# A perceiver block in one kernel: the context products of the rest tiles in two passes instead of three, with a transfer between partitions for the second copy of the numerators

## The chip, the cores and the metric

The kernel runs on one core of one Trainium2 chip, as one launch. The metric is the device time of the whole launch in microseconds (us), the median of the runs. TensorE (PE in the profile), VectorE (DVE), ScalarE (ACT), GpSimd (POOL) and SyncE (SP, which issues most transfers) each run their own list of instructions in order and wait for each other by semaphores.

## What is computed

The block is a cross attention of 8 x 64 queries to 8 x 1601 context rows, then a causal self attention, then a gated feed-forward with ternary weights. The change lies in the cross attention:

```python
q = rmsnorm((layernorm(x) @ Wq).reshape(8, 64, 16, 128), gq)
k = rmsnorm((ctx @ Wk).reshape(8, 1601, 16, 128), gk)
v = (ctx @ Wv).reshape(8, 1601, 16, 128)
attn = softmax(einsum("bqhd,bkhd->bhqk", q, k) / sqrt(128))
x = x + einsum("bhqk,bkhd->bqhd", attn, v).reshape(8, 64, 2048) @ Wo
```

## The kernel before

All large products are in float32 made of rounded halves: an operand is kept as `hi` (rounded to the matmul's type) and `lo = x - hi`, and `products` (L35 to L38) issues three matmuls for one product, hi*hi (L36), lo of one side (L37) and lo of the other (L38). ScalarE makes the `hi`, VectorE the `lo` (`low_part`, L42).

**Tiles.** The 1601 context rows of a batch are 13 tiles of 128 rows: 12 whole ones and a **rest tile**, which holds 65 rows: 64 "own" rows in one half of the partitions (which half alternates with the batch's parity) and the single last row, in the other half, among the last rows of the other batches of that parity. `left_mask` puts out all rows that don't count (their numerators become 0). 8 batches give 104 tiles and 104 **steps** s; `t` is the tile's place in its batch (0 to 12). The rest tile is the 13th tile (t = 12) of batches 0, 1, 2, 4 and 6 and t = 10 of batches 3 and 5 (t = 5 of batch 7).

**One step** on TensorE has up to 48 matmuls of 512 columns: four banks of keys (`key_bank`, 6 matmuls each, for tile s), two halves of scores of tile s - 1, and the **weighted context** of an earlier tile in two parts (`weighted_context`, 6 each). The order is keys 0, scores, keys 1, scores, keys 2, context part 0, keys 3, context part 1. Key bank 2 of a step may start only once ScalarE has squared bank 0 of the same step, since they share a PSUM bank; bank 0 waits likewise for the squares of bank 2 of the step before, called `sq` (L1874).

**The softmax** runs 14 steps behind: the maximum of a batch must be known before a tile's `exp`. A tile in this second half is called a **slot**: slot u is worked on in step u + 14 and its context products come in step u + 15. VectorE does for a step: `ring - col_max` (L1271), the lower numerators `p_lo`, the running sum, the scaling of the scores (L1239, or L1244 for a rest tile), the running maximum (L1262), `cT_lo`, in some steps a ternary round for the feed-forward's weights (rows `w_q`), the sum of squares `k_sum` and `k_mean`, and `cn_lo`, the lower part of the context tile. ScalarE does the squares (L1880), `exp` (L1900), `p_hi`, `cn_hi`, and the logarithm and exponential that guess 1/rms from `k_mean` (`k_log`, `k_rstd`); its squares of the next step stand behind that guess.

**A batch end** is the step with t = 0 in which GpSimd does two all-reduces over the partitions: the batch's maxima (`col_max`, L2270), as soon as VectorE's last L1262 is done, and then the sums of the batch before (`col_sum`, L2277). VectorE meanwhile makes `k_mean`, `cn_lo`, `p_lo` and then the first L1271 of the new batch, which needs the new maxima. ScalarE goes on with that slot's `exp`, the logarithm of the sums (L1923), its exponential (L1927), and only then `sq` of that step; VectorE then refines the reciprocal (L1315). There are seven such steps, called E2 to E8 here: E2 to E7 are the steps with t = 0 of batches 2 to 7 (at about 336, 479, 615, 758, 894 and 1036 us of the trace), E8 (1132 us) is a step of batch 7, in which some steps carry two slots. The slot of a batch end is a rest tile at E2, E3, E4, E6 and E8 (those of batches 0, 1, 2, 4, 6); at E5 and E7 it is a whole tile, and the rest tiles of batches 3 and 5 have their context products one step before E5 and E7 respectively. The steps of an odd batch have ternary rounds at t = 3, 4, 5, 6 in a row, those of an even one at 3, 5, 6.

`fq_raw` (4 KiB a partition) takes the folded queries of the coming batches, two loads for each, issued by SP.

## Time and profile before

| | us |
|---|---|
| median of 3 runs | 1445.12 (1445.11 to 1445.13) |
| the profiled execution | 1445.53 |
| its span | 1443.6 |
| TensorE busy | 1428.5 (99%), 6925 matmuls |
| VectorE busy | 1239.7 (86%) |
| ScalarE busy | 992.6 (69%) |
| GpSimd busy | 149.2 (10%) |
| cross attention's tile steps | about 85 to 1200 us of the span |

TensorE's granted clock is full in every slice. A row of the timeline gives the start, the duration, the engine and line, the output and inputs with their shapes; what stands in square brackets at the end is the idle time of the engine before it and what ended it. Matmuls overlap in the records: each lasts 0.39 us and the next starts 0.23 us after it, so their rate is read from the starts. In the same way a VectorE row's duration has some 0.08 us that overlap the next row.

### The profile page before, as it was taken

To read this page: it belongs to the slowest core of one execution; us is meant where nothing else is said; L and a number is where in the kernel's file an instruction comes from. 1 tells how busy PE (TensorE), PEld (TensorE's weight loads), DVE (VectorE), ACT (ScalarE), POOL (GpSimd) and SP (SyncE) were. 2 spreads that over 40 slices of the span, in tenths; PEclk is the share of its full clock that TensorE was granted. 3 is DMA by queue.
4 is the path that set the end of the run, shared out by engine and by line. 5 is a ranking of instruction groups with operands and counts; after the bars stand their busy time and mean duration, and the time that the engine had idled before them with its cause. 6 is when DMAs were issued, how large, how long until landed. Compare 5 with 4: busy or idle time off the path is not lost.

```text
span 1443.6 us, 22391 instructions
## 1 busy us (share of the span) xinstructions
PE 1428.5 (99%) x6925; PEld 1176.1 (81%) x6925; DVE 1239.7 (86%) x1997; ACT 992.6 (69%) x3681; POOL 149.2 (10%) x114
## 2 busy tenths in 40 slices
PE   9999999999999999999999999999999999999999
PEld 7778888888888888888888888888887887888887
DVE  8756888999999999999999999998899899877644
ACT  5676777776777678677777776777676666656432
POOL 2210000002000200020002002000200210011342
PEclk9999999999999999999999999999999999999999
DMA  6542332322232233212321331122211034631000
GB/s 204 179 136 85 100 96 63 92 77 73 78 92 78 70 98 93 74 55 84 103 68 58 106 103 52 63 70 59 70 59 45 19 107 145 237 152 70 25 1 30
DMA packets 105622, 125.17 MB, mean 87 GB/s; under 512 B 10912, under 2 KB 80288, under 8 KB 104352
## 3 DMA queue, kind: packets, MB, share of 16 engines
q1 hardware_dynamic: 98208, 116.40, 26.0%
q10 hardware_dynamic: 7296, 7.34, 1.5%
q8 instruction: 56, 0.92, 0.2%
q14 instruction: 62, 0.51, 0.1%
HBM read 101.59 MB, written 22.12 MB: 86 GB/s over the span
## 4 chain that ended last, share of the span: by engine, by line
PE 81%; DVE 14%; issue 3%; ACT 2%; DMA 0%; POOL 0%; DVEq 0%; ACTq 0%
PE ps L36 25%; PE ps L38 24%; PE ps L37 24%; DVE ring L1271 3%; DVE p_lo L42 2%; PE ps L994 2%; PE ps L995 2%; PE ps L1013 1%; PE ps L1014 1%; DVE ring L1239 1%; ACT ps L1880 1%; DVE k_sum L1196 0%; ACT recip L1923 0%; DVE wq_lo L42 0%; DVE q_rstd L1151 0%
## 5 line engine op out<-in xcount | busy, mean ns | idle before, releaser
L1880 ACT ACTIVATE ps<-ps 128x128 f32<-128x128 f32 x1212 | 316.6, 261 | 118.9 <-PE ps L38 117.2
L36 PE MATMUL ps<-wk_hi,cT_hi 128*128 128x512 f32 x808 | 315.8, 391 | 1.4 <-ACT sq L1874 0.5
L38 PE MATMUL ps<-wk_hi,cT_lo 128*128 128x512 f32 x808 | 314.5, 389 | 0.0
L37 PE MATMUL ps<-wk_lo,cT_hi 128*128 128x512 f32 x808 | 314.4, 389 | 0.0
L1880 ACT ACTIVATION_READ_ACCUMULATOR ps<-ps 128x1 f32 x1212 | 224.5, 185 | 0.0
L36 PEld LDWEIGHTS ps<-wk_hi,cT_hi 128*128 128x128 f32 x808 | 151.7, 188 | 37.1 <-issue 3.4
L38 PEld LDWEIGHTS ps<-wk_hi,cT_lo 128*128 128x128 f32 x808 | 151.7, 188 | 31.7
L37 PEld LDWEIGHTS ps<-wk_lo,cT_hi 128*128 128x128 f32 x808 | 151.7, 188 | 31.1
L36 PE MATMUL ps<-fq_hi,cT_hi 128*128 128x512 f32 x416 | 161.9, 389 | 0.0
L38 PE MATMUL ps<-fq_hi,cT_lo 128*128 128x512 f32 x416 | 161.9, 389 | 0.0
L37 PE MATMUL ps<-fq_lo,cT_hi 128*128 128x512 f32 x416 | 161.8, 389 | 0.0
L36 PE MATMUL ps<-p_hi,cn_hi 128*128 128x512 f32 x400 | 156.0, 390 | 0.6 <-DVE p_lo L42 0.6
L37 PE MATMUL ps<-p_lo,cn_hi 128*128 128x512 f32 x400 | 155.7, 389 | 0.0
L38 PE MATMUL ps<-p_hi,cn_lo 128*128 128x512 f32 x400 | 155.6, 389 | 0.0
L1271 DVE TENSOR_TENSOR ring<-ring,col_max 128x1024 f32<-128x1024 f32 x99 | 143.7, 1455 | 1.4 <-POOL col_max L2270 1.4
L1239 DVE TENSOR_TENSOR ring<-ps,k_rstd 128x1024 f32<-128x1024 f32 x96 | 117.3, 1221 | 27.6 <-PE ps L38 25.0
L42 DVE TENSOR_TENSOR p_lo<-ring,p_hi 128x1024 fp32r<-128x1024 f32 x104 | 135.4, 1303 | 0.0
L1900 ACT ACTIVATE ring<-ring 128x1024 f32<-128x1024 f32 x104 | 109.4, 1052 | 37.8 <-DVE ring L1271 37.6
L2270 POOL PARTITION_ALL_REDUCE col_max<-run_max x8 | 26.6, 3322 | 975.5 <-DVE run_max L1262 975.5
L1907 ACT CAST p_hi<-ring 128x1024 fp32r<-128x1024 f32 x104 | 108.5, 1043 | 8.7 <-PE ps L38 8.7
L1262 DVE TENSOR_TENSOR run_max<-run_max,ring 128x1024 f32<-128x1024 f32 x88 | 107.8, 1225 | 3.0
L1305 DVE TENSOR_TENSOR run_sum<-run_sum,ring 128x1024 f32<-128x1024 f32 x83 | 101.3, 1221 | 2.9 <-ACT ring L1900 2.4
(253 smaller groups left out, 2626.9 us busy)
## 6 DMA issues: line engine op xcount, KB each, us to landing
cT_raw<-in_ctxT SPq DMA_DIRECT2D x96, 128.0 KB, 2.7
cn_raw<-in_ctx SPq DMA_DIRECT2D x96, 128.0 KB, 2.3
row_raw<-in_wgu SPq DMA_DIRECT2D x32, 256.0 KB, 2.8
w_raw<-in_wguT SPq DMA_DIRECT2D x32, 256.0 KB, 2.7
qk_scratch<-folded ACTq DMA_DIRECT2D x8, 896.0 KB, 4.2
fq_raw<-qk_scratch SPq DMA_DIRECT2D x14, 512.0 KB, 3.9
pc_scratch<-pc_out SPq DMA_DIRECT2D x7, 1024.0 KB, 4.2
pc_raw<-pc_scratch SPq DMA_DIRECT2D x8, 896.0 KB, 8.4
```

The costliest lines, as they stand in the source:

```text
L36: pe.matmul(dst, l_hi, r_hi, start=first, stop=False)
L37: pe.matmul(dst, l_hi, r_lo, start=False, stop=False)
L38: return pe.matmul(dst, l_lo, r_hi, start=False, stop=last)
L42: return dve.tensor_tensor(lo, src, hi.bitcast(F32), ALU.subtract)
L994: pe.matmul(bank(bk)[:, toks], wt[:, blk, k, ws], zT_hi[:, k, toks], start=k == 0, stop=False)
L1239: dve.tensor_tensor(dst, raw, rstd, ALU.mult).then_inc(scaled, 1)
L1262: dve.tensor_tensor(run_max[0:n], run_max[0:n], ring_slot(s), ALU.max).then_inc(maxed, 1)
L1271: dve.tensor_tensor(ring_slot(u), ring_slot(u), top_of[0:n], ALU.subtract).then_inc(shifted, 1)
L1305: dve.tensor_tensor(run_sum[0:n], run_sum[0:n], ring_slot(u), ALU.add).then_inc(summed, 1)
L1880: done = act.activation(head, head, ACT.Square, accum_out=k_sum[:, i, g * GH + h:g * GH + h + 1])
L1900: act.activation(ring_slot(u), ring_slot(u), ACT.Exp).then_inc(exped, 1)
L1907: act.copy(numerators(u)[0], ring_slot(u)).then_inc(p_hi_done, 1)
```

## The change

**The two passes.** Only half of a rest tile's partitions hold own rows, and the other half holds one row that counts. The changed kernel uses the idle half: for the rest tiles of batches 0 to 6 (`STACKED`) the lower context of the own rows is put in the other half (`hi[own]` and `raw[own]` feed `lo[single]`), opposite a second copy of their upper numerators (`rest_twice`). One matmul then makes what took two. The single row is laid in three times (rows of `rest` at `single`, `single + 4`, `single + 32`) with signs (`turn_sign`, `rest_part`, `whole_row`) so that its own lower parts come out too. The running sum counts it once (`counted`).

**The copies.** ScalarE writes `rest_twice[own]` (64 x 1024) and `cn_lo[own]` (64 x 256); SP issues a transfer of 64 x 1024 floats (256 KB) from the own half to the other half, in its queue of loads; TensorE waits for both. `rest_twice` lies on `fq_raw`, so the first load of a batch's queries moves from t = 7 two batches ahead to t = 3 of the batch before.

**Order.** Where the rest tile ends its batch (batches 0, 1, 2, 4, 6), `cn_lo` and `p_lo` of its slot go ahead of `k_mean` on VectorE, its `cn_hi` goes ahead of the squares of bank 3 on ScalarE, and GpSimd's all-reduce of the sums waits for `p_lo` and `k_mean`. In every step whose slot has t = 0, `sq` goes ahead of the `exp`. Other semaphores are merged (`mask_done`, `causal_sum`) with no change of order.

```diff
@@ weighted_context (PE)
+                if v in STACKED:
+                    pe.wait_ge(own_copied, 2 * b + 1)
+                    pe.wait_ge(doubled, 16 * (b + 1))
+                    for half in range(2):
+                        hh, dst = slice(half * BANK, (half + 1) * BANK), bank(first + c2 * 2 + half)
+                        pe.matmul(dst, c_lo[:, cc], rest_twice[:, hh], start=False, stop=False)
+                        done = pe.matmul(dst, c_hi[:, cc], lo[:, hh], start=False, stop=t == TT - 1)
+                    done.then_inc(av_mm, 1)
+                    return
@@ low_cn (DVE)
+                if s in STACKED:
+                    b, (parity, own, single) = tiles[s][0], own_rows(s)
+                    low_part(dve, lo[single], cn_raw[own, i % 3], hi[own]).then_inc(rest_split, 1)
+                    dve.wait_ge(rest_split, b + 1)
+                    dve.wait_ge(own_copied, 2 * (b + 1))
+                    dve.scalar_tensor_tensor(out=hi[single], in0=cn_raw[single, i % 3], scalar=rest_part[single, parity:parity + 1],
+                                             in1=hi[single].bitcast(F32), op0=ALU.mult, op1=ALU.add).then_inc(cn_lo_done, 1)
+                    return
@@ the steps (DVE)
-                    if u > 0:
+                    if u > 0 and not ends_batch(u - 1):
                         numerator_lo(u - 1)
...
+                ending = [u for u in last if ends_batch(u)]
+                if s in key_of:
+                    key_whole(s)
+                for u in ending:
+                    low_cn(u)
+                    numerator_lo(u)
                 if s in key_of:
                     key_mean(s)
@@ high_cn, rest_own and the steps (ACT)
+                    act.activation(hi, cn_raw[:, i % 3], ACT.Copy, scale=turn_sign[:, parity:parity + 1]).then_inc(cn_hi_done, 1)
+                    act.copy(lo[own], cn_raw[own, i % 3]).then_inc(own_copied, 1)
...
+                act.copy(rest_twice[own], ring_slot(u)[own]).then_inc(own_copied, 1)
...
+                starts = [u for u in slots[:1] if tiles[u][1] == 0]
+                for u in starts:
+                    key_square(s, 2)
+                    exponential(u)
...
+                        if u in STACKED:
+                            rest_own(u)
                         numerator_hi(u)
+                        if ends_batch(u):
+                            high_cn(u)
@@ the steps (POOL)
+                        if ends_batch(u):
+                            pool.wait_ge(p_lo_done, u + 1)
+                            if s in key_of:
+                                pool.wait_ge(k_var, key_of[s] + 1)
                         pool.partition_all_reduce(col_sum[:], run_sum[:], P,
@@ the steps (SP)
-                if tiles[s][1] == FQ_STEPS[1] and tiles[s][0] + 2 < B:
-                    load_fq(tiles[s][0] + 2, 0)
+                if tiles[s][1] == FQ_STEPS[0] - 1 and 0 < tiles[s][0] < B - 1:
+                    if tiles[s][0] > 1:
+                        sp.wait_ge(av_mm, KC * (rest_tile[tiles[s][0] - 2] + 1))
+                    load_fq(tiles[s][0] + 1, 0)
+                for u in steps[s][-1:]:
+                    if u in STACKED:
+                        parity, own, single = own_rows(u)
+                        sp.wait_ge(own_copied, 2 * tiles[u][0] + 1)
+                        sp.dma_start(rest_twice[single].bitcast(F32), rest_twice[own].bitcast(F32)).then_inc(doubled, 16)
```

TensorE, one of the two parts of a rest tile's context (six rows before, four now; `cn` is the context tile, `p` the numerators):

```order
L36 MATMUL ps<-p_hi,cn_hi 128x512
L37 MATMUL ps<-p_lo,cn_hi 128x512
L38 MATMUL ps<-p_hi,cn_lo 128x512
L36 MATMUL ps<-p_hi,cn_hi 128x512
L37 MATMUL ps<-p_lo,cn_hi 128x512
L38 MATMUL ps<-p_hi,cn_lo 128x512
```

```order
L719 MATMUL ps<-rest_twice,cn_lo 128x512
L720 MATMUL ps<-p_lo,cn_hi 128x512
L719 MATMUL ps<-rest_twice,cn_lo 128x512
L720 MATMUL ps<-p_lo,cn_hi 128x512
```

Two matmuls of each part are gone.

VectorE at the batch end E2, from the last running maximum to the first subtraction of the new maxima, before and then now:

```order
L1262 TENSOR_TENSOR run_max<-run_max,ring 128x1024
L42 TENSOR_TENSOR cT_lo<-cT_raw,cT_hi 128x256
L1196 TENSOR_REDUCE k_sum<-sq 128x4
L1200 TENSOR_SCALAR k_mean<-k_sum 128x16
L42 TENSOR_TENSOR cn_lo<-cn_raw,cn_hi 128x256
L42 TENSOR_TENSOR p_lo<-ring,p_hi 128x1024
L1271 TENSOR_TENSOR ring<-ring,col_max 128x1024
```

```order
L1299 TENSOR_TENSOR run_max<-run_max,ring 128x1024
L42 TENSOR_TENSOR cT_lo<-cT_raw,cT_hi 128x256
L1229 TENSOR_REDUCE k_sum<-sq 128x4
L42 TENSOR_TENSOR cn_lo<-cn_raw,cn_hi 64x256
L1215 SCALAR_TENSOR_TENSOR cn_hi<-cn_raw,rest_marks,cn_hi 64x256
L1331 SCALAR_TENSOR_TENSOR p_lo<-ring,rest_marks,p_hi 128x1024
L1237 TENSOR_SCALAR k_mean<-k_sum 128x16
L1308 TENSOR_TENSOR ring<-ring,col_max 128x1024
```

`k_mean` now stands behind `cn_lo`, a new row and `p_lo`, directly ahead of the subtraction.

ScalarE one step later, from the squares to the upper numerators, before and then now:

```order
L1880 ACTIVATE ps,k_sum<-ps 128x128 x8
L1777 CAST cT_hi<-cT_raw 128x256
L1900 ACTIVATE ring<-ring 128x1024
L1923 ACTIVATE recip<-col_sum 128x1024
L1927 ACTIVATE recip<-recip 128x1024
L1874 ACTIVATE sq<-ps 128x512
L1907 CAST p_hi<-ring 128x1024
```

```order
L1938 ACTIVATE ps,k_sum<-ps 128x128 x8
L1830 CAST cT_hi<-cT_raw 128x256
L1932 ACTIVATE sq<-ps 128x512
L1958 ACTIVATE ring<-ring 128x1024
L1988 ACTIVATE recip<-col_sum 128x1024
L1992 ACTIVATE recip<-recip 128x1024
L1965 CAST p_hi<-ring 128x1024
```

`sq` stands ahead of the three long operations instead of behind them.

## Rows read from the trace of the kernel before

**Rows 1.** Busy times of each engine (x instructions) from 500 to 600 us.

```profile
500.00:600.00 100.00, 100.00 (x441) 82.13 (x440) 97.29 (x162) 73.29 (x296) 0.00 (x0) 1.00 0.31 95
```

**Rows 2.** Timeline of TensorE at the first key bank after E2's next step.

```profile
348.98 0.39 PE L38 MATMUL ps<-p_hi,cn_lo 128*128 128x512 f32 x1
349.51 0.47 PE L36 MATMUL ps<-wk_hi,cT_hi 128*128 128x512 f32 x1
349.81 0.39 PE L37 MATMUL ps<-wk_lo,cT_hi 128*128 128x512 f32 x1
```

**Rows 3.** Timeline of ScalarE at the same place.

```profile
345.78 1.06 ACT L1900 ACTIVATE ring<-ring 128x1024 f32<-128x1024 f32 x1 [1.66 <-DVE ring L1271]
346.74 1.05 ACT L1923 ACTIVATE recip<-col_sum 128x1024 f32<-128x1024 f32 x1
348.79 0.58 ACT L1874 ACTIVATE sq<-ps 128x512 f32<-128x512 f32 x1
```

**Rows 4.** Timeline of GpSimd: E2, then the maxima's all-reduce of batch 0, E3, E4.

```profile
336.06 3.32 POOL L2270 PARTITION_ALL_REDUCE col_max<-run_max  x1 [131.43 <-DVE run_max L1262]
339.29 6.96 POOL L2277 PARTITION_ALL_REDUCE col_sum<-run_sum  x1
...
201.33 3.30 POOL L2270 PARTITION_ALL_REDUCE col_max<-run_max  x1 [107.10 <-DVE run_max L1262]
...
478.57 3.33 POOL L2270 PARTITION_ALL_REDUCE col_max<-run_max  x1 [132.32 <-DVE run_max L1262]
...
614.66 3.33 POOL L2270 PARTITION_ALL_REDUCE col_max<-run_max  x1 [126.55 <-DVE run_max L1262]
```

**Rows 5.** Timeline of VectorE at E2 and in the step after it.

```profile
338.49 0.92 DVE L1200 TENSOR_SCALAR k_mean<-k_sum 128x16 f32<-128x16 f32 x1 [1.59 <-ACT ps L1880]
339.05 1.22 DVE L42 TENSOR_TENSOR p_lo<-ring,p_hi 128x1024 fp32r<-128x1024 f32 x1
340.19 5.56 DVE L1271 TENSOR_TENSOR ring<-ring,col_max 128x1024 f32<-128x1024 f32 x1
...
348.92 1.23 DVE L1315 TENSOR_TENSOR pc_out<-col_sum,recip 128x1024 f32<-128x1024 f32 x1 [1.01 <-ACT recip L1927]
```

**Rows 6.** Timeline of VectorE beside the all-reduce at 201.33 us, then at E3.

```profile
202.16 1.15 DVE L1200 TENSOR_SCALAR k_mean<-k_sum 128x16 f32<-128x16 f32 x1
...
480.57 0.43 DVE L42 TENSOR_TENSOR cn_lo<-cn_raw,cn_hi 128x256 fp32r<-128x256 f32 x1
480.91 1.22 DVE L42 TENSOR_TENSOR p_lo<-ring,p_hi 128x1024 fp32r<-128x1024 f32 x1
```

**Rows 7.** Timeline of ScalarE: the logarithm of the sums after E3 and E4.

```profile
488.60 1.05 ACT L1923 ACTIVATE recip<-col_sum 128x1024 f32<-128x1024 f32 x1
...
625.57 1.05 ACT L1923 ACTIVATE recip<-col_sum 128x1024 f32<-128x1024 f32 x1
```

**Rows 8.** Batch 2's third step: last square of bank 0 (ScalarE), key bank 2 (TensorE).

```profile
353.78 0.18 ACT L1880 ACTIVATION_READ_ACCUMULATOR ps<-ps 128x1 f32 x1
...
355.07 0.39 PE L36 MATMUL ps<-wk_hi,cT_hi 128*128 128x512 f32 x1
```

**Rows 9.** The same two operations of batch 3's sixth step.

```profile
529.41 0.18 ACT L1880 ACTIVATION_READ_ACCUMULATOR ps<-ps 128x1 f32 x1
...
529.65 0.50 PE L36 MATMUL ps<-wk_hi,cT_hi 128*128 128x512 f32 x1
```

**Rows 10.** The chain that ended last, about 829 to 831 us (batch 5, t = 7).

```profile
829.81 1.23 ACT ps L1880 x8
...
831.09 0.50 PE ps L36
```

**Rows 11.** Timeline of VectorE: its last idle time before E5.

```profile
732.02 1.23 DVE L1239 TENSOR_TENSOR ring<-ps,k_rstd 128x1024 f32<-128x1024 f32 x1 [0.66 <-PE ps L38]
```

**Rows 12.** Timeline of VectorE at E7.

```profile
1039.12 5.60 DVE L42 TENSOR_TENSOR p_lo<-ring,p_hi 128x1024 fp32r<-128x1024 f32 x1
```

**Rows 13.** DMA issues: KB each and median us to landing.

```profile
row_raw<-in_wgu SPq DMA_DIRECT2D x32, 256.0 KB, 2.8
```

107 lines of the change are left out of this document (81 added, 26 removed).

## The prediction, made before the changed kernel had run

> **What bounds the kernel now.** I read the engines' busy times by stretch first: in a hundred microseconds of the cross attention TensorE has 441 matmuls and no idle time at full granted clock, so one matmul of 512 columns costs 100/441 = 0.2268 us and a step of 48 costs 10.88 us. VectorE is busy 97.29% of the same stretch [rows 1]. So TensorE bounds, with VectorE close under it. The next view is therefore the timeline, for the places where TensorE does stall. There is one after each of the seven batch ends: at E2 the next key bank starts 0.53 us after the matmul before it, 0.30 more than the pitch, and the one behind it again 0.07 late [rows 2]. ScalarE shows why: `sq`, whose bank this is, stands behind `exp` and the two operations on the sums [rows 3], and `exp` waited for VectorE's subtraction, which took 5.56 us [rows 5] beside GpSimd's all-reduce of the sums [rows 4]. After the batch end the question is how far VectorE lags. Its last square of bank 0 ends at about 353.90 (a start of 353.78 and some 0.12) and key bank 2 starts at 355.07, so 1.17 us are left in batch 2 [rows 8]; in batch 3 at t = 5 only 0.12 are left (529.53 to 529.65, itself 0.08 late) [rows 9], and nothing in batch 5 at t = 7, where the chain of work runs from VectorE through the squares into key bank 2 [rows 10]. 0.11 us is what passes at least between the two. So a batch's time is TensorE's, unless VectorE's chain from the refinement of the reciprocal (L1315) is longer: it nearly is in the even batches and is in the odd ones.
>
> **What is removed.** 7 rest tiles x 2 parts x 2 matmuls = 28 matmuls of 0.2268 us: **6.35 us**. And `sq` goes ahead of `exp`, so that the stall of 0.37 us after each batch end goes: 7 x 0.37 = **2.6 us**. If nothing else bounded, that would be 8.95 us.
>
> **What is added off the path.** ScalarE: 64 x 1024 and 64 x 256 copies, about 1.0 and 0.35 us by the same columns' rows (its `exp` of 1024 columns is followed after 0.96 [rows 3]), in a stretch with 27% idle time [rows 1]. The transfer of 256 KB: 2.8 us by the loads of that size [rows 13]; ScalarE's copy ends about when the maxima's all-reduce starts (336 at E2), the products come a step later, after 345 us, so some 5 us are to spare. The waits in SP's queue hold the next tile loads for about 1 us; these are issued two steps ahead. The load of the queries moved to t = 3 has a whole step before it is read. I put all of these at nothing; without that cover each late microsecond would count seven times.
>
> **What is added on VectorE.** One more operation for `cn_lo`, 0.34 us by the pitch of `cn_lo` to the next row [rows 6], some 0.45 with the wait for the first one. The others change their form, not their columns.
>
> **What happens at a batch end.** This is the step on which the result hangs. Times are from X, the start of the maxima's all-reduce.
>
> First, what that all-reduce does to VectorE: `k_mean`, an operation on 16 columns, starts at X + 0.83 beside the one at 201.33 and lasts until X + 1.98 [rows 4, 6]; at E2 it starts at X + 2.43 and lasts until X + 3.35 [rows 4, 5]; but `p_lo`, started at X + 2.34 at E3, takes its ordinary 1.22 [rows 4, 6]. So I read: `cn_lo` and `p_lo` are held until about X + 2.0 and free after. Second, the all-reduce of the sums takes hold at the first boundary between VectorE's operations after its start: at E2 it starts at 339.29, `p_lo` ends at 340.19, the next operation is held, and the all-reduce ends at 346.25, 6.06 after that boundary [rows 4, 5].
>
> In the changed order, `cn_lo` is ready from ScalarE at X + 0.8 to 1.5 and runs at X + 2.0, the new operation ends at X + 2.8, `p_lo` (pitch 1.14, 339.05 to 340.19 [rows 5]) at X + 3.95. `k_mean` starts there and the subtraction 0.1 later, before GpSimd has seen `k_mean`'s semaphore. So the all-reduce of the sums takes hold at the end of the subtraction, X + 5.2, and ends at X + 11.25; the logarithm starts at X + 11.3. Before, it started at X + 10.68 at E2 [rows 3, 4], X + 10.03 at E3 and X + 10.91 at E4 [rows 4, 7] (E6 is taken as E4). The chain from the logarithm to L1315 is unchanged, 2.18 us (346.74 to 348.92 [rows 3, 5]). So VectorE's chain in the new batch starts later: by 0.6 at E2, 1.25 at E3, 0.4 at E4 and E6. Beside that `exp` can't go before `sq`, which is ready at about the old time of `exp`; this adds nothing.
>
> **The sum by batches.**
> Batch 2: TensorE could gain 0.91 + 0.37 = 1.28; the slack of 1.17 lets it gain 1.06, less 0.6 for the later chain, less 0.1 for the stall there: **+0.35**.
> Batches 4 and 6, with the same slack: 1.06 - 0.4 - 0.1 = **+0.55** each.
> Batch 3: no slack at t = 5 to 7, so the saving and the stall's end are both lost, and the later chain comes out whole: **-1.25**.
> Batch 5: the rest tile of batch 3 is saved at the end of batch 4, but VectorE runs without a wait from 732.02 [rows 11] to E5 and then without slack to 831 us [rows 10]. So this saving is lost, and the extra VectorE work before E5 (0.4) and a little of the reordering count: **-0.55**.
> Batch 7: the rest tile of batch 5 brings TensorE to E7 0.91 us earlier with X unmoved. `p_lo` was caught there by the all-reduce of the sums (5.60 us [rows 12]); now it is through before, and the subtraction is caught instead, so `exp` and L1315 come about 0.9 earlier. With that VectorE's chain has room: 0.91 + 0.37 = **+1.25**.
> After E8 the chain is VectorE's to the end of the cross attention; L1315 comes 0.1 later: **-0.1**.
> Sum: 0.35 + 1.10 - 1.25 - 0.55 + 1.25 - 0.1 = 0.8 us. The profiled execution took 1445.53, 0.41 above the median of the runs; 1445.53 - 0.8 = 1444.7 for it, and **1444.3 us** against the median of 1445.12. Own range of this case: each shift is good to 0.4 us in four batches, so 1442.7 to 1446.0.
>
> **A page against the trace.** The Trainium skill, "SBUF — State Buffer", section "SBUF: two separate sides", says that a VectorE operation with two SBUF inputs and a GpSimd operation that reads SBUF exclude each other, and that whichever starts first has the port pair for its whole instruction. The trace agrees on the exclusion (5.56 us for the subtraction) and not on the whole instruction (`p_lo` at E3 ran inside the all-reduce's 3.33 us); taken by the page, the moved operations would wait to the end of it, which is the third rival.
>
> **Rivals.**
> *Nothing later at a batch end.* If the moved operations aren't held in the first 2 us, `p_lo` ends near X + 2.9, the subtraction still waits for the maxima and the all-reduce of the sums takes hold at X + 3.4 as before. Then batches 2, 4 and 6 give 0.95 each, batch 3 about -0.05, batch 5 -0.5, batch 7 +1.25: 3.5 us, **1441.6**. For: `p_lo` at E3 ran beside it [rows 6]. Against: the 1.15 us of `k_mean` [rows 6].
> *TensorE alone decides.* VectorE's lag is taken up elsewhere, all 8.95 us come: **1436.2**. Against: rows 9 and 10, and 97% busy.
> *The maxima's all-reduce holds VectorE to its end (slower).* Place: the batch ends with a rest tile. `cn_lo` starts at X + 3.35, so everything is 1.35 later than in my forecast: the logarithm at X + 12.6. Shifts: 1.9, 2.6, 1.7, 1.7 and at the tail 1.4. Batch 2: 1.06 - 1.9 - 0.1 = -0.95; 3: -2.6; 4 and 6: -0.7 each; 5: -0.55; 7: +1.25; tail: -1.4. Sum -5.65: **1450.8**. It turns slower than before from a delay of about 0.2 us on top of my forecast's in each of the five. For: `k_mean` held to X + 3.35 at E2. Against: `p_lo` at E3.
> *The copy comes late or the two passes cost more than two matmuls*: each microsecond late costs up to seven; for it speaks only that no transfer between partitions is in the trace.
>
> **How the numbers follow.** My case 55%, nothing later 22%, TensorE alone 5%, held to the end or something halfway to it 13%, late copy 5%. The range runs from 1440.0 (the first rival with a spread of 1.6 for its own terms) to 1448.0 (halfway to the third), which leaves out 5% below and some 12% above. A measurement here tells 0.2%, 2.9 us, from no change: faster is below 1442.2. That takes most of the first rival, the second, and a little of my case: 0.29; slower is above 1448.0: 0.15; same 0.56.
>
> **What would show it.** 28 matmuls fewer; no gap of 0.30 at the first key bank after a batch end; the first `cn_lo` of E2 to E4 ending at X + 2.4 and no earlier; the subtraction short (1.2) and the `k_step` row behind it long; the all-reduce of the sums ending at X + 11.2; L1315 at X + 13.5 at E3, where it was at X + 12.2; gaps at key bank 2 in batches 2 to 6 larger than now. If these gaps are missing the saving came through. The forecast is wrong if the logarithm doesn't move against X, or if TensorE idles for the transfer.

## The result: 2.6 us slower, and the profile after

The changed kernel takes 1447.72 us (median; 1447.05 to 1448.19), the kernel before on the same chip 1445.11. The ratio is 1.0018, 95% interval 1.0012 to 1.0024. The forecast was 0.8 us faster; 2.6 us slower lies inside the range and within 0.2%, but on the other side of zero. The profiled execution took 1447.98 with a span of 1445.6 us, 2.0 over the span before.

The page of the changed kernel, with the busy time of each engine and the groups of TensorE that waited (busy, mean ns | idle time before them, what ended it):

```profile
span 1445.6 us, 22421 instructions
## 1 busy us (share of the span) xinstructions
PE 1425.7 (99%) x6897; PEld 1169.5 (81%) x6897; DVE 1246.4 (86%) x2004; ACT 1001.8 (69%) x3695; POOL 152.3 (11%) x134
...
L36 PE MATMUL ps<-wk_hi,cT_hi 128*128 128x512 f32 x808 | 316.6, 392 | 2.9 <-ACT ps L1938 2.7
...
L36 PE MATMUL ps<-p_hi,cn_hi 128*128 128x512 f32 x372 | 145.7, 392 | 3.9 <-DVE pc_out L1384 3.2
```

The 28 matmuls are gone (6925 before, 6897 now). But TensorE waits in two places: at a key bank for ScalarE's squares, and, which no term of the forecast has, at context products for `pc_out` of L1384, the evacuation of the old batch's context banks.

**The batch end itself** went as forecast. GpSimd's all-reduces at E2 and E3:

```profile
335.71 3.32 POOL L2362 PARTITION_ALL_REDUCE col_max<-run_max  x1 [131.64 <-DVE run_max L1299]
340.09 6.91 POOL L2373 PARTITION_ALL_REDUCE col_sum<-run_sum  x1 [1.06 <-DVE k_mean L1237]
478.81 3.33 POOL L2362 PARTITION_ALL_REDUCE col_max<-run_max  x1 [131.81 <-DVE run_max L1299]
483.07 6.92 POOL L2373 PARTITION_ALL_REDUCE col_sum<-run_sum  x1 [0.93 <-DVE k_mean L1237]
```

VectorE at E2, and the first row that needs the sums:

```profile
336.95 1.02 DVE L42 TENSOR_TENSOR cn_lo<-cn_raw,cn_hi 64x256 fp32r<-64x256 f32 x1 [0.41 <-ACT cn_hi L1908]
338.00 0.48 DVE L1215 SCALAR_TENSOR_TENSOR cn_hi<-cn_raw,rest_marks,cn_hi 64x256 fp32r<-64x256 f32 x1
338.52 1.28 DVE L1331 SCALAR_TENSOR_TENSOR p_lo<-ring,rest_marks,p_hi 128x1024 fp32r<-128x1024 f32 x1
339.73 0.17 DVE L1237 TENSOR_SCALAR k_mean<-k_sum 128x16 f32<-128x16 f32 x1
339.80 1.22 DVE L1308 TENSOR_TENSOR ring<-ring,col_max 128x1024 f32<-128x1024 f32 x1
340.94 4.51 DVE L1247 TENSOR_TENSOR k_step<-k_rstd 128x16 f32<-128x16 f32 x1
...
349.22 1.23 DVE L1361 TENSOR_TENSOR pc_out<-col_sum,recip 128x1024 f32<-128x1024 f32 x1 [1.70 <-ACT recip L1992]
```

With X = 335.71: `cn_lo` ends at X + 2.26 (forecast 2.4), the subtraction takes 1.22 and no longer 5.56 [rows 5], the `k_step` row on 16 columns is the one that is held (4.51 us), the sums end at 340.09 + 6.91 = X + 11.29 (forecast 11.25), and L1361 stands at X + 13.51, where L1315 stood at X + 12.86 [rows 4, 5]. At E3 it stands at 492.20, X + 13.39; L1315 stood at X + 12.2. ScalarE's `sq` (344.91) is ahead of `exp` (345.40).

**What comes behind it** did not go as forecast. TensorE in the third step of batch 2 of the changed kernel:

```profile
350.38 0.39 PE L38 MATMUL ps<-fq_hi,cT_lo 128*128 128x512 f32 x1
351.30 0.50 PE L36 MATMUL ps<-wk_hi,cT_hi 128*128 128x512 f32 x1 [0.54 <-ACT ps L1938]
...
353.93 0.39 PE L38 MATMUL ps<-fq_hi,cT_lo 128*128 128x512 f32 x1
354.31 0.50 PE L36 MATMUL ps<-wk_hi,cT_hi 128*128 128x512 f32 x1
...
355.57 0.40 PE L38 MATMUL ps<-wk_hi,cT_lo 128*128 128x512 f32 x1
356.51 0.47 PE L36 MATMUL ps<-p_hi,cn_hi 128*128 128x512 f32 x1 [0.54 <-DVE pc_out L1384]
```

Three stalls over the pitch of 0.227: 0.92 - 0.23 = 0.69 before key bank 1, 0.38 - 0.23 = 0.15 before key bank 2, and 0.94 - 0.23 = 0.71 before the first context product of the new batch, each with about 0.1 more behind it: 1.85 us. The same three stand after E4, E5, E6 and E8, with 1.23 at the first of them after E3. Adding up what the distances between matmul starts from 300 to 1180 us are over the pitch (those over 0.28 us counted), TensorE stood 5.22 us in the kernel before and 13.45 in the changed one. 8.23 more, less the 6.35 saved, is 1.88 us, against the 2.0 of the span (outside this stretch the changed kernel is 0.42 ahead at 328 us and loses 0.3 after 1180 us, which nearly cancel).

Why the third stall is there, the same place in the kernel before shows: the evacuation on VectorE (two rows of 1.22 in one), and the product that writes into the first evacuated bank on TensorE.

```profile
353.71 1.22 DVE L42 TENSOR_TENSOR p_lo<-ring,p_hi 128x1024 fp32r<-128x1024 f32 x1
354.85 2.35 DVE L1338 TENSOR_TENSOR pc_out<-ps,recip 128x1024 f32<-128x1024 f32 x2
```

```profile
356.20 0.39 PE L38 MATMUL ps<-wk_hi,cT_lo 128*128 128x512 f32 x1
356.43 0.39 PE L36 MATMUL ps<-p_hi,cn_hi 128*128 128x512 f32 x1
```

And the evacuation in the changed kernel:

```profile
355.15 2.35 DVE L1384 TENSOR_TENSOR pc_out<-ps,recip 128x1024 f32<-128x1024 f32 x2
```

In the changed kernel, where TensorE waits, the product starts 356.51 - 355.15 = 1.36 us after the evacuation starts. Before it started 356.43 - 354.85 = 1.58 after: only 0.22 us of room, not 1.06 as at key bank 2. The evacuation itself moves with the refinement of the reciprocal: it starts 5.93 us behind it in both kernels (348.92 to 354.85 before, 349.22 to 355.15 now), and VectorE has no idle time in between.

### The profile page after: what moved, and what is told of

The parts are those of the page before. It is cut to its first block and busy times, and to the rows that moved or that the text cites. A ratio compares the mean times of both kernels' runs of the same rounds, so it can differ in the third digit from the quotient of the medians.

```text
span 1445.6 us, 22421 instructions
## 1 busy us (share of the span) xinstructions
PE 1425.7 (99%) x6897; PEld 1169.5 (81%) x6897; DVE 1246.4 (86%) x2004; ACT 1001.8 (69%) x3695; POOL 152.3 (11%) x134
## 5 line engine op out<-in xcount | busy, mean ns | idle before, releaser
L36 PE MATMUL ps<-p_hi,cn_hi 128*128 128x512 f32 x372 | 145.7, 392 | 3.9 <-DVE pc_out L1384 3.2
L37 PE MATMUL ps<-p_lo,cn_hi 128*128 128x512 f32 x372 | 144.8, 389 | 0.0
L38 PE MATMUL ps<-p_hi,cn_lo 128*128 128x512 f32 x372 | 144.8, 389 | 0.0
L1308 DVE TENSOR_TENSOR ring<-ring,col_max 128x1024 f32<-128x1024 f32 x99 | 130.7, 1322 | 1.4 <-POOL col_max L2362 1.4
L42 DVE TENSOR_TENSOR p_lo<-ring,p_hi 128x1024 fp32r<-128x1024 f32 x97 | 118.1, 1218 | 0.0
L1946 ACT ACTIVATE k_log<-k_mean 128x16 f32<-128x16 f32 x101 | 21.8, 216 | 115.8 <-DVE k_mean L1237 115.4
```

The lines of the kernel that those rows point to most:

```text
L36: pe.matmul(dst, l_hi, r_hi, start=first, stop=False)
L37: pe.matmul(dst, l_hi, r_lo, start=False, stop=False)
L38: return pe.matmul(dst, l_lo, r_hi, start=False, stop=last)
L42: return dve.tensor_tensor(lo, src, hi.bitcast(F32), ALU.subtract)
L1308: dve.tensor_tensor(ring_slot(u), ring_slot(u), top_of[0:n], ALU.subtract).then_inc(shifted, 1)
```

## The experiments

Ratios in brackets are against the kernel before on the same chip. The experiments ran on other chips than the changed kernel, so a difference between two medians can be off: by the ratios "under" or "over the changed kernel" comes out up to 0.6 us otherwise, and where that matters both are given. A table that several readings use comes first: TensorE's lag behind the kernel before, in us, taken at the start of a tile's score matmuls, less the same kernel's value at 328 us, where the first 100 us have put the profiled executions 0.3 to 1.3 us ahead (the changed kernel 0.42); + is later, and a kernel with a falling number gains. The columns are the third step after E2, the seventh of batch 3 (E3 and what follows it), the third after E4, the seventh of batch 5, the third after E6 and the third after E7.

```
kernel                         E2     E3+    E4     E5+    E6     E7
changed                      +0.61  +1.85  +2.24  +2.56  +2.92  +1.93
e8_before_two                 0.00  -0.03  -0.02  -0.06  -0.06  -0.99
e11_before_late              +0.69  +1.36  +2.01  +2.00  +2.67  +2.70
e12_before_two_sq            -0.09  -0.05  -0.12  -0.12  -0.22  -1.22
e13_before_two_sq_evac       -0.86  -0.84  -1.69  -1.69  -2.57  -3.91
e17_before_two_sq_late       +0.59  +1.28  +1.84  +1.87  +2.41  +1.38
e4_evacuate_first            -0.20  +1.03  +0.62  +0.97  +0.55  -0.79
e15_mix3                     -0.51  +0.73  -0.16  -0.12  -0.73  -2.08
e16_before_sq_evac           -0.42  -0.38  -0.81  -0.81  -1.22  -1.66
```

### What are the saved passes worth?

**e1_three.** Three passes again, in the changed kernel.

```diff
                         pe.matmul(dst, c_lo[:, cc], rest_twice[:, hh], start=False, stop=False)
+                        pe.matmul(dst, c_hi[:, cc], lo[:, hh], start=False, stop=False)
                         done = pe.matmul(dst, c_hi[:, cc], lo[:, hh], start=False, stop=t == TT - 1)
```

> The changed kernel, but each pair of context products of the rest tiles of batches 0 to 6 repeats one of its two matmuls, so that TensorE makes three passes there again, as before the change (28 matmuls more at 0.227 us, 6.4 us of TensorE; the repeated product makes the output another). Theory 1, the saved passes are mostly given back: after each batch end TensorE of the changed kernel stands still three times in the step of the second tile (0.69 before key bank 1, 0.15 before key bank 2, 0.71 before the first context product), in all more than the 0.91 us that the four saved matmuls give, so 28 matmuls put back go mostly into those stalls: 0.5 to 1.5 us over the changed kernel. Theory 2, TensorE's own work decides: about 6.4 us over the changed kernel.

Measured: 1448.41 us (1.0024, 1.0015 to 1.0034), 0.7 over the changed kernel (0.9 by the ratios) for 6.35 us of TensorE. Theory 1. The matmuls went into the stalls: after E2 the one before key bank 1 is gone, the one before the context product stays (0.71).

```profile
356.72 0.47 PE L36 MATMUL ps<-p_hi,cn_hi 128*128 128x512 f32 x1 [0.54 <-DVE pc_out L1385]
```

**e8_before_two.** The opposite: the kernel before, one pass of the rest tiles left out, nothing else.

```diff
+                    if v in rest_tile[:B - 1]:
+                        dst = bank(first + c2 * 2 + half)
+                        pe.matmul(dst, c_hi[:, cc], hi[:, hh], start=False, stop=False)
+                        done = pe.matmul(dst, c_lo[:, cc], hi[:, hh], start=False, stop=t == TT - 1)
+                        continue
```

> The kernel before with one of the three passes of the rest tiles' context products of batches 0 to 6 simply left out (28 matmuls of 0.227 us, 6.4 us of TensorE; the output lacks the upper context times the lower numerators there). Nothing else of the change is in it, so this is what the saved passes are worth by themselves. Theory 1, they fall into waits of the batch ends, as putting them back into the changed kernel cost only 0.7 us: 0 to 1.5 us under the kernel before. Theory 2, the kernel before has no such stalls and they are worth most of their time: 4 to 6.4 us under it, and it is the rest of the change that gives the gain back.

Measured: 1444.07 us (0.9994, 0.9985 to 1.0003): 0.85 saved of 6.35. Theory 1, though the interval still holds 1. At E2 the four matmuls come back whole as a longer wait for ScalarE. TensorE, then ScalarE:

```profile
348.48 0.47 PE L36 MATMUL ps<-wk_hi,cT_hi 128*128 128x512 f32 x1 [1.04 <-ACT sq L1879]
```

```profile
347.75 0.58 ACT L1879 ACTIVATE sq<-ps 128x512 f32<-128x512 f32 x1
```

The stall of [rows 2] has grown from 0.30 to 1.20, and after E2 TensorE stands at 0.00 in the table. Only the rest tiles of batches 3 and 5, whose products don't stand at a batch end, can gain, and of these two the first is lost at E5 and the second kept: -0.99 at E7. So at a batch end the chain through the maxima, the sums and ScalarE bounded the kernel before already. Rows 2 said so: a stall there means that TensorE had no say.

### Is the transfer hidden?

**e2_no_transfer.** No transfer, no wait for it; the first pass reads `lo`.

```diff
-                    pe.wait_ge(doubled, 16 * (b + 1))
...
-                        pe.matmul(dst, c_lo[:, cc], rest_twice[:, hh], start=False, stop=False)
+                        pe.matmul(dst, c_lo[:, cc], lo[:, hh], start=False, stop=False)
...
-                        sp.wait_ge(own_copied, 2 * tiles[u][0] + 1)
-                        sp.dma_start(rest_twice[single].bitcast(F32), rest_twice[own].bitcast(F32)).then_inc(doubled, 16)
```

> The changed kernel without the transfer of the upper numerators between partitions and without TensorE's wait for it; the first pass reads the tile of the lower numerators in its place, so the output is another. Theory 1, the transfer is hidden: TensorE shows no idle time before the rest tiles' products, so nothing changes: -0.3 to +0.3 us against the changed kernel. Theory 2, the transfer in the loads' queue, or the wait for it, costs something that the rows don't name: 1 to 2.6 us under the changed kernel, which would be the whole loss.

Measured: 1447.62 us (1.0019), 0.1 under the changed kernel. Hidden, as forecast: in the changed kernel the seven transfers land 2.9 to 3.3 us after they are issued, at E2 from 335.59 us, and the products that read them start at 344.7. ScalarE's two copies are still in this run; it doesn't test them.

### What do the late sums cost?

**e11_before_late.** The kernel before, with the sums' all-reduce made late and nothing else.

```diff
+                        if u in rest_tile:
+                            pool.wait_ge(p_lo_done, u + 1)
                         pool.partition_all_reduce(col_sum[:], run_sum[:], P,
```

> The kernel before with one wait more on GpSimd: the sums' all-reduce of batches that end with their rest tile waits for the lower numerators, so that it takes hold behind the subtraction as in the changed kernel (about 1 us later than before). Nothing else of the change is in it. Theory 1, the late sums alone are what the change pays with: the changed kernel is 3.65 us over the kernel before with only the passes saved (1447.7 against 1444.07), so the wait costs 2 to 3.7 us. Theory 2, the extra operation on the context (0.34 us of VectorE at each rest tile) and the longer forms cost most of that: this kernel stays within 1 us of the kernel before.

Measured: 1448.16 us (1.0021, 1.0012 to 1.0030), **3.0 us slower** than before. Theory 1: this one property of the change costs as much as its whole loss of 2.6 us (the two intervals overlap, so no more can be said). GpSimd and VectorE at E2:

```profile
334.74 3.32 POOL L2270 PARTITION_ALL_REDUCE col_max<-run_max  x1 [131.52 <-DVE run_max L1262]
339.12 6.95 POOL L2279 PARTITION_ALL_REDUCE col_sum<-run_sum  x1 [1.06 <-DVE p_lo L42]
```

```profile
338.87 1.22 DVE L1271 TENSOR_TENSOR ring<-ring,col_max 128x1024 f32<-128x1024 f32 x1
340.00 4.51 DVE L1210 TENSOR_TENSOR k_step<-k_rstd 128x16 f32<-128x16 f32 x1
```

The sums end at X + 11.33 where they ended at X + 10.19 [rows 4]. `sq` still stands behind the logarithm, and the stall at the key bank is 0.99 where it was 0.30. The table shows the same step of 0.65 to 0.7 at E2, E3, E4 and E6 (some 0.5 more at E8), and none at E5 and E7, where no all-reduce was made late.

**e3_sums_at_once.** The changed kernel without its waits on GpSimd.

```diff
-                        if ends_batch(u):
-                            pool.wait_ge(p_lo_done, u + 1)
-                            if s in key_of:
-                                pool.wait_ge(k_var, key_of[s] + 1)
```

> The changed kernel, with GpSimd's two waits ahead of the sums' all-reduce (for the lower numerators and for the key means) taken out, so that it starts right behind the maxima's all-reduce, as before the change, about 1.1 us earlier. Theory 1, the waits are there because a running all-reduce holds the next VectorE row: that row is now the key means, ahead of the subtraction of the maxima. The key means then end about 3 us later, the squares and the next step's key bank 2 are late by 2 to 3 us at each of the batch ends 2, 3, 4 and 6, while the logarithm of the sums is 1 us early: 0 to 4 us over the changed kernel, 1.6 taken. Theory 2, only the late sums cost time: about 1.1 us less at each of the batch ends where the chain through the logarithm binds, 1.5 to 3 us under the changed kernel.

Measured: 1456.85 us (1.0085, 1.0071 to 1.0099), 9.1 over the changed kernel. By the ratios it is 9.7. The direction is theory 1's; the size is over twice the top of what it expected. VectorE, then TensorE at E2:

```profile
339.36 4.51 DVE L1237 TENSOR_SCALAR k_mean<-k_sum 128x16 f32<-128x16 f32 x1
343.79 1.21 DVE L1308 TENSOR_TENSOR ring<-ring,col_max 128x1024 f32<-128x1024 f32 x1
```

```profile
345.55 0.50 PE L36 MATMUL ps<-wk_hi,cT_hi 128*128 128x512 f32 x1 [2.40 <-ACT ps L1938]
...
348.02 0.63 PE L720 MATMUL ps<-p_lo,cn_hi 128*128 128x512 f32 x1
348.45 0.63 PE L719 MATMUL ps<-rest_twice,cn_lo 128*128 128x512 f32 x1
```

`k_mean` is held, the squares wait for it, TensorE stands 2.56 us, and then comes what the expectation didn't have: the matmuls follow each other at 0.43 us. Its stretch of 346.3 to 349.8 (columns: us; busy time of PE, PEld, DVE, ACT, POOL with instructions; granted clock; DMA):

```profile
346.30:349.80 3.50, 3.50 (x10) 2.71 (x10) 0.94 (x2) 2.59 (x7) 0.00 (x0) 0.51 0.00 0
```

Ten matmuls where the changed kernel has 17: the granted clock is at its lower level of 1.2 GHz for that stretch. The same follows E4 and E8. So the two waits in the change are well placed: without them the change would have cost 11.9 us.

### Is the evacuation the step that was missed?

**e12_before_two_sq.** Both good parts of the change in the kernel before: the two passes of e8_before_two and the `sq` move.

```diff
+                if v in rest_tile[:B - 1]:
...
-                        exponential(u)
+                starts = [u for u in slots[:1] if tiles[u][1] == 0]
+                for u in starts:
+                    key_square(s, 2)
+                    exponential(u)
```

> The kernel before with the two good parts of the change alone: one of three passes of the rest tiles left out (the output lacks the upper context times the lower numerators there), and the whole key square ahead of the exponential on ScalarE. By the sums of the prediction, whose only bound behind a batch end was key bank 2 with 1.17 us of slack, this gains about 3.5 us (1441.6). Theory 1, the bound that the prediction missed is the first context product of the new batch, which waits for the evacuation of the old batch's banks and had only some 0.2 us left: it gains no more than the two parts alone did, 0.2 + 0.85, so 0.7 to 1.5 us under the kernel before (1443.4 to 1444.2), with a stall of about 1.2 us before that product after each batch end. Theory 2, the prediction's: 3 to 4 us under it.

Measured: 1443.86 us (0.9991, 0.9982 to 1.0000), 1.3 under the kernel before. Theory 1; by the forecast's own slack it should have been 3.5. TensorE, then VectorE:

```profile
354.66 0.39 PE L38 MATMUL ps<-wk_hi,cT_lo 128*128 128x512 f32 x1
355.59 0.47 PE L36 MATMUL ps<-p_hi,cn_hi 128*128 128x512 f32 x1 [0.54 <-DVE pc_out L1345]
```

```profile
354.23 2.35 DVE L1345 TENSOR_TENSOR pc_out<-ps,recip 128x1024 f32<-128x1024 f32 x2
```

1.36 us after the evacuation starts, as in the changed kernel. The stall is 0.70, not the 1.2 expected; the rest stands at the key banks ahead of it (0.11 at 350.7, 0.14 and 0.11 from 353.4 us).

**e13_before_two_sq_evac.** The same, with half of the evacuation ahead of the subtraction on VectorE, and the exponential behind the squares of bank 1 on ScalarE (shown under e4_evacuate_first).

```diff
+                    if early:
+                        evacuate(tiles[u - 1][0] - 1, (0,))
+                        for v in SUB_IN.get(u, [u]):
+                            subtract_max(v)
+                        evacuate(tiles[u - 1][0] - 1, (1,))
...
```

> The same, with the first half of the evacuation ahead of the subtraction in the second tile's step of batches 2 to 6 (1.13 us earlier). Theory 1, the evacuation was the last thing there: at the batch ends 2, 3, 4 and 6 most of the stall of 1.2 us goes, down to the slack of key bank 2: 2.5 to 4 us less than the kernel with the two parts alone, 1440 to 1441.5. Theory 2, the chain that starts at the logarithm of the sums holds key bank 1 or 2 anyway: within 1 us of the kernel with the two parts alone.

Measured: 1441.34 us (0.9973, 0.9963 to 0.9983), 2.5 under e12_before_two_sq and 3.8 under the kernel before. Theory 1. VectorE, then TensorE:

```profile
353.47 1.22 DVE L1349 TENSOR_TENSOR pc_out<-ps,recip 128x1024 f32<-128x1024 f32 x1
354.60 1.22 DVE L1282 TENSOR_TENSOR ring<-ring,col_max 128x1024 f32<-128x1024 f32 x1
355.73 1.22 DVE L1349 TENSOR_TENSOR pc_out<-ps,recip 128x1024 f32<-128x1024 f32 x1
```

```profile
355.28 0.39 PE L36 MATMUL ps<-p_hi,cn_hi 128*128 128x512 f32 x1
```

No stall is left there; the table shows 0.85 to 0.88 gained at each of E2, E4 and E6, where e12_before_two_sq gained 0.07 to 0.10, and nothing at E3, where batch 3 takes it back at its sixth step.

**e4_evacuate_first.** The same edit in the changed kernel (at E2 to E7). In both, ScalarE's exponential goes behind the squares of bank 1; no run has the one move without the other:

```diff
-                    elif tiles[u][1] > 0:
+                    elif tiles[u][1] > 0 and not early_evacuation(u):
...
+                    if early_evacuation(u):
+                        for v in SUB_IN.get(u, [u]):
+                            exponential(v)
```

> The changed kernel, with the first half of the evacuation of the old batch's context banks (1.1 us of VectorE's work) put ahead of the subtraction of the maxima in the step of the second tile of batches 2 to 6, and the exponential behind the squares of key bank 1 on ScalarE to make up for it. Theory 1, the stall of 0.7 us before the first context product of a batch is lost time and is the last of its step: it goes at the batch ends 2, 4 and 6 (0.5 to 0.8 us each) and partly at 3: 1.5 to 2.4 us under the changed kernel. Theory 2, the stall only takes the place of one at the next key bank, which VectorE's order makes late anyway: -0.3 to +0.3 us against the changed kernel.

Measured: 1445.11 us (1.0002, 0.9993 to 1.0011), 2.6 under the changed kernel, 2.3 by the ratios: the top of theory 1. VectorE, then TensorE:

```profile
354.07 1.22 DVE L1388 TENSOR_TENSOR pc_out<-ps,recip 128x1024 f32<-128x1024 f32 x1
355.20 1.22 DVE L1312 TENSOR_TENSOR ring<-ring,col_max 128x1024 f32<-128x1024 f32 x1
```

```profile
355.87 0.39 PE L36 MATMUL ps<-p_hi,cn_hi 128*128 128x512 f32 x1
```

The context product starts 0.23 us after the matmul before it. The stall of 0.70 before key bank 1 stays: that one comes from the late sums.

**e16_before_sq_evac.** All three passes, and the better order: e13_before_two_sq_evac with the passes put back.

```diff
-                if v in rest_tile[:B - 1]:
...
                 for half in range(2):
                     hh = slice(half * BANK, (half + 1) * BANK)
```

> The kernel before, all three passes kept, with the whole key square ahead of the exponential and the first half of the evacuation ahead of the subtraction: the pair to the kernel with two passes and the same order (1441.34). Theory 1, with the evacuation out of the way TensorE's saved passes count in part: 1 to 2.5 us over that kernel, so 1442.3 to 1443.8, which would also be under the kernel before. Theory 2, the saved passes fall into stalls as ever, the order alone gives the gain: 1441.3 to 1442.2.

Measured: 1443.36 us (0.9988, 0.9979 to 0.9997). Against e13_before_two_sq_evac (by ratios, since the chips differ: 0.9988 - 0.9973 = 0.0015) the saved passes are worth 2.2 us here, where they were worth 0.85 in the kernel before. Theory 1: they count in part once the evacuation is out of the way. Read the other way round, the evacuation first is worth 2.5 us with the passes saved and some 1.4 without (this run against e6_before_sq, by the ratios): each of the two needs the other.

### Do the parts add up?

**e6_before_sq.** The one move on ScalarE, alone in the kernel before.

```diff
+                for u in starts:
+                    key_square(s, 2)
+                    exponential(u)
...
-                key_square(s, 2)
+                if not starts:
+                    key_square(s, 2)
```

> The kernel before with one part of the change alone: on ScalarE the whole key square of the step goes ahead of the exponential of a new batch's first tile. Theory 1, as the prediction costs it: the exponential waits for VectorE's subtraction anyway (held to 8.3 us after the maxima's all-reduce begins) and the key square fits into that wait, so ScalarE is some 0.5 us earlier behind it: 0 to 1.5 us under the kernel before. Theory 2, the move costs: the bank of the square comes late from TensorE and holds the exponential up: 0 to 1.5 us over.

Measured: 1444.70 us (0.9998, 0.9989 to 1.0007): 0.2 us, inside theory 1 but not clear of noise. The stall of 0.37 goes, and 0.31 comes back before the context product of the same step, at 356.12 us. The forecast had 2.6 us for this in its list of what is removed.

**e17_before_two_sq_late.** Passes, order and late sums, without the added operations (the two passes, the `sq` move and the wait of e11_before_late): e12_before_two_sq with

```diff
+                        if u in rest_tile:
+                            pool.wait_ge(p_lo_done, u + 1)
```

> The kernel before with everything that the change does to the order and TensorE, and nothing that it adds to VectorE and ScalarE: two of three passes at the rest tiles of batches 0 to 6 (the output lacks the upper context times the lower numerators there), the whole key square ahead of the exponential, and GpSimd's wait for the lower numerators ahead of the sums. The parts alone gave 1443.86 (passes and order) and +3.0 (the wait). Theory 1, the late sums and the added operations both count: 1446.4 to 1447.1, and the rest up to the changed kernel's 1447.7 is the added operation on the context's lower half (0.34 us at seven rest tiles). Theory 2, the late sums are the whole of it: 1447.4 to 1448.

Measured: 1446.40 us (1.0012, 1.0003 to 1.0020), 1.4 over the kernel before. Theory 1. From e12_before_two_sq's -1.3 the late sums make +2.7, and 1.2 us are left to the changed kernel's +2.6. The table puts 0.57 of that in E3 and batch 3 (1.85 against 1.28), where VectorE has no slack, and nothing at E2. GpSimd's row at E3 shows where it comes from:

```profile
481.84 6.91 POOL L2288 PARTITION_ALL_REDUCE col_sum<-run_sum  x1 [0.43 <-DVE p_lo L42]
```

Behind a start of the maxima's all-reduce at 478.08 the sums end at X + 10.67, in the changed kernel at X + 11.18; at E2 they end at X + 11.32 and X + 11.29. So at E3 the change makes them 0.5 later than the wait alone does. At E7 the two kernels are still only 0.55 apart, and the rest of the 1.2 stands nowhere in the table. I didn't try the added operation on the context alone, and the intervals of the two ratios overlap; the 1.2 is a remainder, not a measurement of that operation.

### Can the loss be turned?

**e5_sums_before_exp.** Another order at the batch end of the changed kernel.

```diff
-                        if ends_batch(u):
-                            pool.wait_ge(p_lo_done, u + 1)
-                            if s in key_of:
-                                pool.wait_ge(k_var, key_of[s] + 1)
-                    numerator_lo(u)
...
+                for u in ending:
+                    numerator_lo(u)
...
+                    if u > 0:
+                        sum_log(tiles[u - 1][0])
+                        sum_guess(tiles[u - 1][0])
                     exponential(u)
```

> The changed kernel with the batch end ordered in another way: GpSimd's two waits out, the key means ahead of the lower numerators on VectorE (so that the lower numerators, not the key means, are the row that the sums' all-reduce holds), and ScalarE's logarithm and guess ahead of the exponential of the new batch's first tile. Theory 1, what is lost hangs on the time at which the sums end: they end at about 9.4 to 10.4 us after the maxima's all-reduce begins where it is 11.3 in the changed kernel, the guess's row on VectorE follows at 11.6 to 12.6 where it is 13.5, and each batch end gains some part of 0.9 to 1.9 us: 2 to 6 us under the changed kernel. Theory 2, at batch ends 2, 4 and 6 the order on VectorE in the next step sets the stalls, so only batch 3 gains, 1 to 1.9 us. Theory 3, the held lower numerators now come too late for TensorE: 0 to 5 us over.

Measured: 1444.50 us (0.9999, 0.9990 to 1.0007), 3.2 under the changed kernel (2.7 by the ratios). Theory 1: at E2 the sums end at X + 10.15 and L1361 is at X + 12.37. At E3 they didn't come earlier. There, in GpSimd's rows:

```profile
478.12 3.33 POOL L2366 PARTITION_ALL_REDUCE col_max<-run_max  x1 [131.97 <-DVE run_max L1299]
481.36 7.94 POOL L2373 PARTITION_ALL_REDUCE col_sum<-run_sum  x1
```

X + 11.18: it took hold one row later, and the exponential, now behind the guess, was some 4 us late with it.

**e7_both.** The last edit and e4_evacuate_first together: e5_sums_before_exp with

```diff
-                        evacuate(tiles[u - 1][0] - 1)
+                        evacuate(tiles[u - 1][0] - 1, (0,))
+                        for v in SUB_IN.get(u, [u]):
+                            subtract_max(v)
+                        evacuate(tiles[u - 1][0] - 1, (1,))
...
```

> The two edits together: the first half of the evacuation ahead of the subtraction in the second tile's step, which alone gave 2.6 us against the changed kernel (1445.1 against 1447.7), and the batch end with the key means first, no waits of GpSimd, and logarithm and guess ahead of the exponential. Theory 1, two stalls at different places, the gains add: 2.6 us plus the gain of the second edit alone, so 3.5 to 8 us under the changed kernel, 1440 to 1444, faster than the kernel before. Theory 2, an earlier guess and the earlier evacuation pay for the same stall: the result is that of the better one alone.

Measured: 1444.59 us (0.9996, 0.9987 to 1.0005), 3.1 under the changed kernel, no better than e5_sums_before_exp. Theory 2: an earlier guess moves the evacuation earlier too, so both edits pay for the same stall.

**e14_mix and e15_mix3.** e7_both, with the exponential ahead of the logarithm again where the sums are late.

```diff
+                    if tiles[u][0] == 3:
+                        exponential(u)
                     if u > 0:
                         sum_log(tiles[u - 1][0])
                         sum_guess(tiles[u - 1][0])
+                    if tiles[u][0] != 3:
                         exponential(u)
```

> A version that may beat both kernels: the changed kernel with first half of the evacuation first, key means first, no waits of GpSimd, and logarithm and guess ahead of the exponential, except at the start of batch 3, where the exponential stays ahead of them. There the all-reduce of the sums took hold one row later than at the other batch ends (it took 7.94 us where the others took 6.9 to 7.1), so that the logarithm was no earlier and the exponential 3.9 us late, and TensorE stood 2.29 us before key bank 1, against 1.23 with the exponential first. Theory 1, that stall is lost time: 1 to 2.5 us under the kernel with both edits (1444.6), so 1442.1 to 1443.6. Theory 2, batch 3 is bound by VectorE at its sixth step whatever its start: no difference, 1444.6.

Measured: 1444.56 us (0.9995, 0.9986 to 1.0004), no difference to e7_both. But the run doesn't decide what its expectation asks: the condition moved the exponential at E4, not at E3, so the stall of 2.31 us at E3 was still there, and the low clock behind it:

```profile
494.80:497.60 2.80, 2.80 (x8) 2.22 (x7) 2.80 (x4) 1.71 (x12) 0.00 (x0) 0.50 0.16 50
```

The condition of e15_mix3 takes both batch ends:

```diff
-                    if tiles[u][0] == 3:
+                    if tiles[u][0] in (2, 3):
```

> The kernel of the last mixed order once more, with the exponential ahead of the logarithm at the third batch end (E3, 478 us) too: the edit before had put it ahead at the fourth (E4) only, where the stall before key bank 1 went from 0.58 to none, while at E3 the 2.31 us stood as before, with TensorE's clock at half for 3.5 us behind it. Theory 1, that stall and the half clock are lost time: E3 goes like the kernel with the evacuation alone (1.23 before key bank 1, no half clock), 1.5 to 2.5 us less than 1444.56: 1442.1 to 1443.1. Theory 2, batch 3 is bound by VectorE at its sixth step: 0 to 0.5 us less.

Measured: 1443.63 us (0.9989, 0.9981 to 0.9998). It lies between the two theories, 0.9 us under e14_mix. The stall at E3 is 1.23 and the clock stays full, but batch 3 still takes part of it back: +1.24 in the table from E2 to E3+. This kernel computes what the changed kernel computes and is 4.1 us under it and 1.4 under the kernel before, as e16_before_sq_evac, with three passes, is 1.65 under it. Both intervals lie below 1; both gains are under the 0.2% at which the forecast calls a kernel faster.

## Why the prediction was wrong

**The step that failed** is in the sum by batches: "Batch 2: TensorE could gain 0.91 + 0.37 = 1.28; the slack of 1.17 lets it gain 1.06", used again for batches 4 and 6. The slack of key bank 2 was read right [rows 8], and it wasn't the least one. The first context product of the new batch, 1.4 us later on the same engine, waits for the evacuation on VectorE and had 0.22. With 0.22 in place of 1.06, and the delays of L1361 as measured (X + 13.51 - 12.86 = 0.65 at E2, 0.44 at E4 and E6), the terms are 0.22 - 0.65 - 0.1 = -0.53 for batch 2 and 0.22 - 0.44 - 0.1 = -0.32 each for batches 4 and 6. The trace shows -0.61, -0.39 and -0.36: 1.45 us forecast for the three terms together and -1.36 measured, 2.8 of the 3.4 us between forecast and result. e12_before_two_sq and e13_before_two_sq_evac show it by themselves: the same gain is refused with the evacuation late, and comes with it early (0.09 and 0.86 at E2). And where the evacuation is early in the changed kernel (e4_evacuate_first), the forecast's own terms come out: in the table it gains 0.20, 0.41 and 0.42 at E2, E4 and E6 (0.35, 0.55 and 0.55 forecast), and stands at -0.79 after E7 (-0.9 forecast).

**What held.** The batch end: which rows are held, the sums at X + 11.3, L1361 at X + 13.5 (13.39 at E3). At E7, as forecast, the subtraction is held in place of `p_lo`, and L1361 stands at X + 12.29, where L1315 stood at X + 13.22. Batch 3: -1.25 forecast, -1.24 measured; most of it is lost at E3 already, but e4_evacuate_first, which loses little there, loses 1.23 by the seventh step all the same, so the bound that the forecast names is real. The transfer and SyncE's queue at nothing: e2_no_transfer. ScalarE's copies have no run of their own; at E2 e17_before_two_sq_late, which lacks them, stands at 0.59 and the changed kernel at 0.61. That most of the 8.95 us would be lost: e1_three, e8_before_two. That *the maxima's all-reduce holds VectorE to its end* isn't so: `cn_lo` ended at X + 2.26. The rival *nothing later at a batch end* fell with the sums at X + 11.29, and e12_before_two_sq shows that even without later sums it would have given 1.3 us, not 3.5.

**What was off in size.** From the third step after E4 to the seventh of batch 5, the saved rest tile of batch 3 and E5 together cost 0.32 (-0.55 forecast). The rest tile of batch 5 and E7 gave 0.99 (+1.25 forecast): a stall of 0.22 + 0.08 stays before a context product after E7, the evacuation once more. From there to the end it was -0.4 in place of -0.1. The last batch has the three stalls too, and a stall of 1.95 before 1196.89 was followed by a stretch of low clock, 0.50 from 1198.4 to 1201.6, where the kernel before kept 1.00. That stretch is worth some 0.2 at the end: e2_no_transfer, with a stall of 1.94 there and no low clock behind it, loses 0.13 from 1179 us to the end, the changed kernel 0.33. The two signs by which the forecast would be wrong, that "the logarithm doesn't move against X" or that "TensorE idles for the transfer", didn't come; it was wrong in another way. It named larger gaps at key bank 2 as the sign to look for, and the largest came one bank earlier and one product later.

**The page against the trace.** The Trainium skill, "SBUF — State Buffer", section "SBUF: two separate sides", gives the port pair that VectorE and GpSimd share to whichever starts first of a VectorE operation with two SBUF inputs and a GpSimd operation that reads SBUF, for its whole instruction. In the changed kernel `k_step` at E2 was held until 345.45, 1.55 us before the all-reduce of the sums ended (347.00; the logarithm that waits for it starts at 347.03). So for this instruction the trace agrees on the exclusion and not on its end, and the forecast was right to go by the rows. One of its own readings was a little short: `p_lo` at E3 [rows 6] began inside the maxima's all-reduce and ended at 482.13, 0.23 behind its end at 481.90.

## What to carry to other kernels

A stall of TensorE at a batch end, however short, says that other engines set the time there: work taken from TensorE ahead of it comes back as a longer stall, and one experiment that only leaves the work out shows this in 0.85 us for 6.35. Where slack decides a sum, take the least over every wait that TensorE meets until it is in step again, not that of the one bank that is known to be tight; here an evacuation ahead of a subtraction (and an exponential moved to suit it) was worth 2.5 us once the passes were saved, where the saved passes alone were worth 0.85. A change that makes a collective late is paid at each place where its result is waited for, so measure that delay alone before the rest is costed.

## What the chip showed that I hadn't expected

A stall can cost more than its length. In e3_sums_at_once 2.56 us of waiting at E2 and in e14_mix 2.31 us at E3 were each followed by about 3.5 us at the lower of TensorE's two clock levels (0.51 and 0.50 granted, matmuls 0.43 apart in place of 0.227), which is 1.6 us more of TensorE's time: eight matmuls at 0.2 extra. What of it reaches the end depends on the waits behind it: by the table's measure e14_mix, with the longer stall (2.31 against 1.23) and the low clock, stood 2.4 us behind e15_mix3 right after E3, and 0.9 at the end of that batch. Not every stall of a size did it: at the tail of the cross attention a stall of 1.95 in the changed kernel was followed by the low clock, one of 1.94 in e2_no_transfer wasn't; why stays open.

The sums' all-reduce takes 6.23 us at E5 in all 17 kernels, and 6.2 to 7.9 at the other batch ends: 6.30 at E3 of the kernel before, where the VectorE row behind which it takes hold ends 0.25 after its start, 6.96 at E2, where that is 0.90. It holds whichever VectorE row comes next, wide or small: 5.56 us for a subtraction of 1024 columns [rows 5], 4.51 us for one of 16 columns, 4.51 for `k_mean`, which has one tensor input. Why it let one more row pass at E3 in e5_sums_before_exp (7.94 us, as in e3_sums_at_once, e7_both, e14_mix and e15_mix3), though VectorE came to a boundary 0.75 us after its start, stays open; the forecast's rule, that it takes hold at the first boundary, doesn't hold there.
